# A two-layer vision model on eight cores: attention's end, the routing front and the experts' loop of layer 0 in another order

## The chip, the cores and the metric

The kernel runs on 8 cores of one Trainium2 chip. Every core works on one of two images (four cores have the same image, each turned by another quarter), so layer 0 is computed four times over and each core writes its own quarter of layer 1's result. There is no exchange between the cores. The time is the device time of the slowest core, in microseconds (us); "before" is 1462.96 us, the median of 3 runs (1462.23 to 1467.34).

## What is computed

The change lies in layer 0 alone. There the reference does this (norms, the convolution and layer 1 left out):

```python
x = x + _L0_conv_ref(_ln_c(x), ...)          # softmax attention over 2304 tokens, 8 heads of 32,
                                             # + 3x3 taps of v, then w_proj and b_proj
t = _to_tokens(x)                            # 2304 tokens of 256 numbers
t = t + _L0_ffn_ref(_ln_t(t), ...)
# _L0_ffn_ref: 8 experts of 256 -> 1024 -> 256, the best two for each token
logits = xt @ Wr + br
top_p, top_idx = jax.lax.top_k(softmax(logits), 2)
weights = top_p / top_p.sum(axis=-1, keepdims=True)
xn = (xt - mu) * jax.lax.rsqrt(var + LN_EPS)
xe = xn[None, :, :] * ln_g[:, None, :] + ln_b[:, None, :]
h = gelu(einsum('end,edh->enh', xe, W1) + b1[:, None, :])
y = einsum('enh,ehd->end', h, W2) + b2[:, None, :]
out = (weights[:, :, None] * y[top_idx]).sum(axis=1)
```

## The kernel before

The program is a row of blocks. In each block the five engines run their own lists and wait for each other by semaphores; at its end GpSimd drains what it has in flight, and a barrier holds all engines. At a block's start SyncE clears the semaphores of the block before, one instruction each. Three blocks matter here.

**Attention** (`softmax_attention`) goes through 18 units (2 groups of 4 heads, 9 units of 256 queries). GpSimd adds pairs of probability tiles (L1016), divides a unit's result (L994), adds the tap products (L989) and splits the experts' weights into two 16-bit parts (L1000). After the last unit VectorE divides it (L950, L953), and then GpSimd adds the taps of the second group to the output in 12 bands of 192 tokens (`add_taps`, L975); the last unit's 256 queries lie in the last two bands.

**The front** (`norm_route`) works on 9 chunks of 256 tokens. TensorE multiplies by w_proj (`outputs`) and turns a chunk (`turn`); VectorE adds (`add`), takes statistics (`stats`, `invert`); ScalarE roots and normalises; GpSimd adds b_proj (`bias`, L1869, 18 pieces) and makes the 16-bit remainder (`low`, L1874). `normalise(c)` waits for `low(c-2)`, whose buffer it takes. The chunks are routed in two batches (chunks 0 to 5, and 6 to 8): `choose` finds the two experts of each token, `ranks` counts, `split_place` turns a rank into a row and a column of a table, `share_out` makes the two weights, `make_lows` and `make_cols` write one-hots (`low_hot` 128 wide, `col_hot` 144 wide, one of each for a tile of 128 tokens and a choice), `enter` multiplies them into a table of tokens by slot, `tile_owners` finds the expert of each of 26 tiles, `tile_columns` and `tile_rows` the rows to gather. The early batch's `col_hot` are GpSimd's, in 3 pieces of 8. SyncE stores the normalised rows with their 8 expert weights in DRAM (`x_tok`, L1565), once for each batch. GpSimd then gathers two experts' weight blocks (`ask_block`, L1921) and the rows of three tiles (`ask_rows`, L1929).

**The experts** (`sorted_experts`) take 26 tiles: 17 wide ones of 256 slots and 9 narrow ones of 128, mostly in the order wide, narrow, wide. Each tile has a weight block of 128 x 4364 numbers (2.23 MB) in a ring of four. For a tile j TensorE does turn(j+1), the hidden products of j (8 groups, L153 to L155), and the output products of j-1 (L2034 to L2036). ScalarE takes 8 gelus and 8 copies (L2074, L2080), VectorE 8 remainders (L2122). Then ScalarE takes x of the next tile (`take_x`, L2062, L2063), which needs the next tile's block, as its gain and shift lie there; VectorE makes its remainder (`low_x`, L2089), then takes y of tile j-1 (`take_y`, L2112). GpSimd scatters y with an add into DRAM (L1990, one DMA for each 128 slots) and behind it asks for the block of tile j+3 in the place that j-1 leaves (L1921).

## Time and profile before

| | us |
|---|---|
| median of 3 runs | 1462.96 |
| the profiled execution | 1465.5 |
| its longest core (core 5) | 1463.5 |
| the next (core 7) | 1460.9 |
| end of attention: last probabilities to the block's end (core 5) | 676 to 691.9 |
| the front (core 5) | 691.9 to 781.1 |
| the experts (core 5) | 781.1 to 1065.6 |

All traces below are of core 5. A row of the order of time gives the start in us, how long it took, the engine, the line, the operation, what was written from what, and how many like it were merged; in brackets stands how long the engine was idle before it and who ended that. A DMA is shown at its issue; the time to its landing is another view. Matmuls are pipelined, so TensorE's durations overlap.

### The profile page before, as it was taken

How to read it: one execution, taken by the hardware profiler on the slowest of the kernel's cores; microseconds unless marked ns; L12 is line 12 of the kernel's file. 1: busy time of each engine (PE TensorE's matmuls, PEld its weight loads, DVE VectorE, ACT ScalarE, POOL GpSimd, SP SyncE). 2: the span in 40 equal slices, each digit the busy share in tenths (PEclk: the TensorE clock that was granted, in tenths of full speed). 3: DMA queues.
4: the chain of work that ended last, by engine and by line, in shares of the span. 5: the costliest groups of instructions: out<-in, count | busy, mean ns of one | idle time of the engine just before them, and what ended most of it. 6: DMA issues, size and time to landing. Idle time of an engine off the chain costs nothing. (4 is left out here: it accounts for less than half of the span.)

```text
span 1463.5 us, 48093 instructions; the slowest of 8 cores (1446.5 to 1463.5 us)
## 1 busy us (share of the span) xinstructions
PE 1217.0 (83%) x20945; PEld 958.7 (66%) x20945; DVE 888.7 (61%) x1766; ACT 835.2 (57%) x1410; POOL 847.2 (58%) x604
## 2 busy tenths in 40 slices
PE   5868999999999999996724989999667498698697
PEld 4542579867876776674624878888555287586566
DVE  3427878778887787861672554555346645366468
ACT  3321577777777788775514777777416435353134
POOL 3023369878878888896652555455223399930154
PEclk8885999999999999998866999999967799899779
DMA  4249222224222332220045799999352642621030
GB/s 122 87 147 227 53 70 73 70 76 123 73 74 70 100 103 73 70 64 35 9 160 182 222 271 264 275 244 274 87 136 74 185 101 56 141 61 32 1 102 31
DMA packets 90179, 168.90 MB, mean 115 GB/s; under 512 B 11816, under 2 KB 76080, under 8 KB 84336
## 3 DMA queue, kind: packets, MB, share of 16 engines
q1 hardware_dynamic: 77968, 96.28, 23.7%
q0 software_dynamic: 12000, 69.55, 16.7%
q8 instruction: 164, 2.69, 0.8%
q14 instruction: 47, 0.39, 0.1%
HBM read 124.71 MB, written 42.08 MB: 114 GB/s over the span
## 5 line engine op out<-in xcount | busy, mean ns | idle before, releaser
L933 DVE TENSOR_REDUCE part_max<-m_ps 128x1 f32<-128x512 f32 (+1 forms) x720 | 417.8, 632 | 123.0 <-PE m_ps L767 121.3
L906 ACT ACTIVATE prob<-s_ps 128x1024 f32<-128x1024 f32 x324 | 330.1, 1024 | 122.0 <-PE s_ps L786 120.3
L1016 POOL TENSOR_TENSOR prob<-prob 128x1024 f32<-128x1024 f32 x108 | 256.3, 2379 | 126.8 <-ACT prob L906 101.1
L767 PE MATMUL m_ps<-ks,qs 96*32 96x512 f16 (+1 forms) x2880 | 278.8, 374 | 16.7 <-DMA ks<-qk_scratch 13.0
L786 PE MATMUL s_ps<-qs,ks 128*32 128x256 f16 x5184 | 228.8, 275 | 17.8 <-ACT prob L906 10.2
L798 PE MATMUL acc_ps<-prob,vs 128*32 128x256 f32 x2592 | 226.4, 383 | 1.7 <-issue 1.3
L786 PEld LDWEIGHTS s_ps<-qs,ks 128*32 128x32 f16 x5184 | 173.9, 97 | 63.9 <-ACT prob L906 14.1
L767 PEld LDWEIGHTS m_ps<-ks,qs 96*32 96x32 f16 x2880 | 109.0, 97 | 55.9 <-DVE part_max L933 25.5
L1990 POOL DMA_INDIRECT acc_scratch<-y,row_of x43 | 70.2, 1631 | 126.3 <-DVE parts L2098 74.1
L798 PEld LDWEIGHTS acc_ps<-prob,vs 128*32 128x32 f32 x2592 | 105.2, 110 | 44.7 <-ACT taken_sb L851 6.4
L2122 DVE TENSOR_TENSOR hl<-h,hh 128x256 f16<-128x256 f32 (+1 forms) x208 | 78.8, 379 | 79.8 <-ACT hh L2080 79.8
L1276 ACT ACTIVATE kept<-s_ps 128x768 f32<-128x768 f32 x90 | 72.9, 811 | 94.1 <-PE s_ps L1205 94.1
L1306 DVE TENSOR_SCALAR kept<-s_ps 128x768 f32<-128x768 f32 x90 | 86.0, 956 | 65.2 <-PE s_ps L1205 65.2
L153 PE MATMUL h_ps<-x,w 128*128 128x256 f16 (+1 forms) x416 | 102.7, 261 | 23.0 <-DVE x L2089 20.7
L2074 ACT ACTIVATE h<-h_ps,w 128x256 f32<-128x256 f32 (+1 forms) x208 | 88.2, 424 | 57.3 <-PE h_ps L155 56.6
L1205 PE MATMUL s_ps<-qs,ks 124*32 124x192 f16 x2880 | 107.8, 251 | 12.6 <-issue 8.5
L1220 PE MATMUL acc_ps<-kept,vs 128*32 128x192 f32 x1440 | 107.3, 335 | 10.0 <-issue 9.2
L1205 PEld LDWEIGHTS s_ps<-qs,ks 124*32 124x32 f16 x2880 | 86.5, 98 | 26.0 <-issue 14.3
L154 PE MATMUL h_ps<-x,w 128*128 128x256 f16 (+1 forms) x416 | 102.3, 260 | 0.0
L155 PE MATMUL h_ps<-x,w 128*128 128x256 f16 (+1 forms) x416 | 102.3, 260 | 0.0
L2034 PE MATMUL y_ps<-w,hh 128*128 128x256 f16 x344 | 93.8, 273 | 0.0
L2036 PE MATMUL y_ps<-w,hl 128*128 128x256 f16 x344 | 93.8, 273 | 0.0
(322 smaller groups left out, 2601.3 us busy)
## 6 DMA issues: line engine op xcount, KB each, us to landing
raw<-in_L_ffn_W SPq DMA_DIRECT2D x16, 1024.0 KB, 9.5
w_scratch<-parts SPq DMA_DIRECT2D x16, 1024.0 KB, 5.4
ks<-in_penalties SPq DMA_DIRECT2D x12, 504.0 KB
ks<-qk_scratch SPq DMA_DIRECT2D x9, 576.0 KB, 10.0
v_scratch<-v_tok SPq DMA_DIRECT2D x12, 384.0 KB, 3.0
w_in<-in_L_ffn_w SPq DMA_DIRECT2D x16, 256.0 KB, 3.1
qs<-qk_scratch SPq DMA_DIRECT2D x54, 64.0 KB, 7.0
ks<-qk_scratch SPq DMA_DIRECT2D x24, 144.0 KB, 4.8
```

Source lines behind the costliest of these rows:

```text
L153: pe.matmul(out, w_hi, x_hi, start=first, stop=False)
L154: pe.matmul(out, w_hi, x_lo, start=False, stop=False)
L155: return pe.matmul(out, w_lo, x_hi, start=False, stop=last)
L767: mm = pe.matmul(m_ps[quarter * HD:(quarter + 1) * HD, n % BANKS, 0:size], qs[unit % Q_RING][0:3 * HD, h, first:first + HD], ks[unit // Q_ ...
L786: mm = pe.matmul(s_ps[i % 2][quarter * HD:(quarter + 1) * HD, h], ks[unit // Q_UNITS][:, h, first:first + HD], qs[unit % Q_RING][:, h], st ...
L798: mm = pe.matmul(acc_ps[h * HD:(h + 1) * HD, 0:QB], vs[unit // Q_UNITS][:, kt, h * HD:(h + 1) * HD], prob[:, i % PROBS, h], start=kt == 0, ...
L906: act.activation(prob[:, i % PROBS], s_ps[i % 2][:], ACT.Exp, scale=SCALE).then_inc(weighed, 1)
L933: dve.tensor_reduce(part_max[:, b, h * Q_TILES + tile, run:run + 1], m_ps[:, n % BANKS, 0:KEY_RUNS[run][1]], AX.X, ALU.max).then_inc(item_ ...
L1016: pool.tensor_tensor(prob2[:, pair % 2], prob[:, i % PROBS], prob[:, (i + 1) % PROBS], ALU.add).then_inc(paired, 1)
L1205: mm = pe.matmul(out.rearrange("p (b t) -> p b t", b=OWN_ROWS // BAND), ks[p % 2][:, h, key:key + CELL], queries_of(qs[g][:, h], block), s ...
L1220: mm = pe.matmul(acc_ps[h * HD:(h + 1) * HD, p % 2, 0:QUERIES], vs[g][:, row * CELLS + col, h * HD:(h + 1) * HD], kept[:, n % KEPT, h], st ...
L2034: pe.matmul(out, hh[:, b, m, tok], w2(j % W_RING, 0, m), start=m == 0, stop=False)
```

## The change

1. Attention: 10 of the 12 bands of the second group are added as soon as the unit before the last has been divided, 2 after the last. b_proj is added in attention, one piece of 256 tokens behind each unit's last pair of probabilities.
2. Front: b_proj is gone from GpSimd's list. The rows are stored chunk by chunk, and the 8 weights of each row in a store of their own for each batch. `low_hot` is written for a whole batch by one VectorE instruction for each of the two choices, and the token number is multiplied into `col_hot` instead. GpSimd does two of its three pieces of `col_hot` right behind `low(5)`, then `low(6)` to `low(8)`. VectorE does `share_out` of the last batch ahead of `tile_owners`. GpSimd asks for one block, then the front ends; the rows of three tiles and three blocks are asked for in the experts' block.
3. Experts: x of the next tile is taken behind the fourth of the eight gelus, its remainder behind VectorE's fourth remainder.
4. Front and experts end without GpSimd's drain. The waits for all scatters and stores stay.

```diff
-            def add_taps(tile, quarter):
+            def add_taps(tile, bands, units):
...
-                pool.wait_ge(divided, Q_UNITS * (tile + 1))
+                pool.wait_ge(divided, Q_UNITS * tile + units)
...
                 if slot == 5:
+                    x = x_cm[:, tile, unit_in * QB:(unit_in + 1) * QB]
+                    pool.tensor_scalar(x, x, b_proj[:, tile:tile + 1], None, ALU.add).then_inc(biased, 1)
...
-            for quarter in range(4):
-                add_taps(CT - 1, quarter)
+            full = (Q_UNITS - 1) * QB // BAND_TOKENS
+            add_taps(CT - 1, range(full), Q_UNITS - 1)
+            add_taps(CT - 1, range(full, BANDS), Q_UNITS)
...
-    def block(self):
+    def block(self, gathers=False):
...
-        with self.nc.Block() as block:
+        with self.nc.Block(no_gpsimd_drain=gathers) as block:
...
+            for c in range(NCH):
+                sp.wait_ge(n_ready, c + 1)
+                sp.wait_ge(low_ready, c + 1)
+                sp.dma_start(x_tok[c * CH:(c + 1) * CH, 0:C].rearrange("(t p) c -> p t c", p=P),
+                             rows[:, c * PAIR:(c + 1) * PAIR, 0:C]).then_inc(stored, 16)
+                for b in range(LAST):
+                    if last_of[b] == c - 1:
+                        store_notes(b)
+            store_notes(LAST)
...
+                for s in range(2):
+                    done = dve.tensor_tensor(low_hot[:, s, tiles], counting[:, 0:P].unsqueeze(1).broadcast_to(size),
+                                             low32[:, s, tiles].unsqueeze(2).broadcast_to(size), ALU.is_equal)
...
+            share_out(LAST)
             tile_owners()
-            share_out(LAST)
...
-            bias(0)
             pool.memset(spare[:], 0.0).then_inc(spare_set, 1)
-            for c in range(1, NCH):
-                bias(c)
             for c in range(NCH):
                 low(c)
                 for b in range(LAST):
-                    if last_of[b] == c - 1:
+                    if last_of[b] == c:
                         note(b)
-                    if last_of[b] < c and c - last_of[b] <= EARLY_PIECES:
-                        make_cols(b, c - last_of[b] - 1)
+                        make_cols(b, range(2))
+                    if c == NCH - 1:
+                        note(LAST)
+                        make_cols(b, range(2, EARLY_PIECES))
             pool.wait_ge(w_row_ready, 1)
+            pool.wait_ge(stored, 16 * (NCH + len(BATCHES)))
             ask_block(pool, w, w_in, w_dram, w_row, 0)
-            note(LAST)
-            for j in range(1, W_AHEAD):
-                ask_block(pool, w, w_in, w_dram, w_row, j)
-            pool.wait_ge(row_ready, 1)
-            pool.wait_ge(spare_stored, 16)
-            pool.wait_ge(stored, 16 * len(BATCHES))
-            for j in range(ROW_AHEAD):
-                ask_rows(pool, x_rows, rows_in, x_tok, row_of, j)
...
+            for j in range(ROW_AHEAD):
+                ask_rows(pool, x_rows, rows_in, x_tok, row_of, j)
+            for j in range(1, W_RING):
                 ask_block(pool, w, w_in, w_dram, w_row, j)
...
-                if j + 1 < TILES:
-                    take_x(j + 1)
+                    if m == NEXT_AFTER and j + 1 < TILES:
+                        take_x(j + 1)
...
-                if j + 1 < TILES:
-                    low_x(j + 1)
+                    if m == NEXT_AFTER and j + 1 < TILES:
+                        low_x(j + 1)
```

GpSimd's list from the front's remainders (`rows<-n`) to its first ask before the change (the three rows ahead of the first `col_hot` are the notes, a token's two weights):

```order
L1874 TENSOR_TENSOR rows<-n_190,rows 128x2x256 x7
L1884 TENSOR_TENSOR rows<-part,other 128x12x8
L1892 TENSOR_SCALAR col_hot<-counting,col_214 128x144 x8
L1874 TENSOR_TENSOR rows<-n_190,rows 128x2x256
L1892 TENSOR_SCALAR col_hot<-counting,col_214 128x144 x8
L1874 TENSOR_TENSOR rows<-n_190,rows 128x2x256
L1892 TENSOR_SCALAR col_hot<-counting,col_214 128x144 x8
L1921 DMA w<-w_scratch,w_row 128x4364
```

After it, where `sort_numbers` holds the token numbers:

```order
L1884 TENSOR_TENSOR rows<-n_191,rows 128x2x256 x6
L1894 TENSOR_TENSOR rows<-part,other 128x12x8
L1903 TENSOR_SCALAR col_hot<-counting,col_215,sort_numbers 128x144 x16
L1884 TENSOR_TENSOR rows<-n_191,rows 128x2x256 x3
L1894 TENSOR_TENSOR rows<-part,other 128x6x8
L1903 TENSOR_SCALAR col_hot<-counting,col_215,sort_numbers 128x144 x8
```

What moved: 16 `col_hot` stand in one run ahead of the last three remainders, 8 behind them. `low(6)`, on which `normalise(8)` waits, stood ahead of all 24 before.

GpSimd's list from its first ask for a block to its first scatter, before the change (the front ends between the five row gathers and the two blocks):

```order
L1921 DMA w<-w_scratch,w_row 128x4364
L1921 DMA w<-w_scratch,w_row 128x4364
L1929 DMA x_rows<-x_tok,row_of 128x264 x5
L1921 DMA w<-w_scratch,w_row 128x4364 x2
L1929 DMA x_rows<-x_tok,row_of 128x264 x3
L1990 DMA acc_scratch<-y,row_of 2560x256 x2
```

And after, where the front ends behind the first block:

```order
L1925 DMA w<-w_scratch,w_row 128x4364
L1933 DMA x_rows<-x_tok,row_of 128x264 x5
L1925 DMA w<-w_scratch,w_row 128x4364 x3
L1933 DMA x_rows<-x_tok,row_of 128x264 x3
L1997 DMA acc_scratch<-y,row_of 2560x256 x2
```

The row gathers stand behind the front's barrier now, and blocks 1 to 3 behind them; block 1 was asked for inside the front before.

ScalarE's list at the end of the first tile before (`h` is a gelu, `hh` its copy, `x` the next tile's input), where x stands behind the eighth gelu and the next tile's gelus (128x128) follow:

```order
L2074 ACTIVATE h_286<-h_ps,w 128x256
L2080 ACTIVATE hh<-h_286 128x256
L2062 ACTIVATE x_284<-x_ps,w 128x128
L2063 ACTIVATE x<-x_ps,w 128x128
L2062 ACTIVATE x_284<-x_ps,w 128x128
L2063 ACTIVATE x<-x_ps,w 128x128
L2074 ACTIVATE h_286<-h_ps,w 128x128
L2080 ACTIVATE hh<-h_286 128x128
```

And in the middle of the first tile after, where x stands behind the fourth gelu and four more of the same tile (128x256) follow:

```order
L2081 ACTIVATE h_286<-h_ps,w 128x256
L2087 ACTIVATE hh<-h_286 128x256
L2069 ACTIVATE x_284<-x_ps,w 128x128
L2070 ACTIVATE x<-x_ps,w 128x128
L2069 ACTIVATE x_284<-x_ps,w 128x128
L2070 ACTIVATE x<-x_ps,w 128x128
L2081 ACTIVATE h_286<-h_ps,w 128x256
L2087 ACTIVATE hh<-h_286 128x256
```

What moved is x with its wait for the next block: half a tile earlier, and ahead of gelus five to eight.

## Rows read from the trace of the kernel before

**Rows 1.** Three tiles of the experts: busy time (x count) by engine, clock, DMA share, GB/s
```profile
core 5: us, PE busy (x) PEld busy (x) DVE busy (x) ACT busy (x) POOL busy (x), PEclk, DMA share, GB/s
835.29:865.27 29.98, 27.90 (x288) 24.92 (x285) 15.34 (x44) 22.52 (x60) 16.24 (x13) 1.00 0.94 272
```

**Rows 2.** GpSimd (POOL) in order of time, attention's end and the front's start
```profile
633.93 2.37 POOL L1016 TENSOR_TENSOR prob<-prob 128x1024 f32<-128x1024 f32 x1 [1.67 <-ACT prob L906]
...
673.64 2.39 POOL L1016 TENSOR_TENSOR prob<-prob 128x1024 f32<-128x1024 f32 x1
...
684.98 6.58 POOL L975 TENSOR_TENSOR out_cm<-out_cm,tap_sum 128x192 f32<-128x192 f32 x12 [8.96 <-DVE out_cm L953]
...
694.30 14.40 POOL L1869 TENSOR_SCALAR x_cm<-x_cm,b_proj 128x256 f32<-128x256 f32 x16
```

**Rows 3.** ScalarE in order of time, third chunk of the front
```profile
709.91 0.56 ACT L1659 ACTIVATE n<-t_ps,shift_back,rstd 128x256 f32<-128x256 f32 x1 [2.66 <-POOL rows L1874]
```

**Rows 4.** VectorE in order of time, second half of the front
```profile
729.68 5.75 DVE L1761 TENSOR_SCALAR low_hot<-counting,low,sort_numbers 128x128 f16<-128x128 f16 x24
...
745.92 0.17 DVE L1775 COPY counts<-rank_ps 128x8 f32<-128x8 f32 x1 [0.97 <-PE rank_ps L1606]
...
756.64 2.09 DVE L1769 TENSOR_SCALAR col_hot<-counting,col 128x144 f16<-128x144 f16 x12
...
763.94 0.19 DVE L1834 CAST row_of<-unit 128x52 int32<-128x52 f32 x1
```

**Rows 5.** GpSimd in order of time, the front's one-hots and its gathers
```profile
731.00 5.25 POOL L1892 TENSOR_SCALAR col_hot<-counting,col 128x144 f16<-128x144 f16 x8
...
746.05 1.15 POOL L1874 TENSOR_TENSOR rows<-n,rows 128x512 f16<-128x512 f32 x1
...
772.90 0.95 POOL L1929 DMA_INDIRECT x_rows<-x_tok,row_of  x1 [17.10 <-DMA x_tok<-rows]
```

**Rows 6.** SyncE's queue and TensorE, from the front's last store into the experts
```profile
754.66 0.36 SPq L1565 DMA_DIRECT2D x_tok<-rows  x1
...
781.14 1.44 PE L2009 MATMUL x_ps<-ident,x_rows 128*128 128x128 f16 x12 [18.05 <-PEq L113]
```

**Rows 7.** Experts, 800 to 1040: TensorE's waits for x (us in all, how many, mean)
```profile
PE h_ps L153 <- DVE x L2089: 15.1, 8, 2.0
```

**Rows 8.** Experts in order of time: VectorE's split rhythm in a wide and a narrow tile
```profile
790.46 0.42 DVE L2122 TENSOR_TENSOR hl<-h,hh 128x256 f16<-128x256 f32 x1 [0.39 <-ACT hh L2080]
...
800.30 0.29 DVE L2122 TENSOR_TENSOR hl<-h,hh 128x128 f16<-128x128 f32 x1 [0.31 <-ACT hh L2080]
```

**Rows 9.** Experts: VectorE's y, GpSimd's scatters and asks, ScalarE's take of x
```profile
865.03 0.88 DVE L2112 SCALAR_TENSOR_TENSOR y<-y_ps,slot_weight,bias 128x256 f32<-128x256 f32 x2 [0.56 <-PE y_ps L2036]
...
866.18 1.61 POOL L1990 DMA_INDIRECT acc_scratch<-y,row_of  x1 [2.91 <-DVE parts L2098]
870.10 1.00 POOL L1921 DMA_INDIRECT w<-w_scratch,w_row  x1 [0.27 <-issue]
...
872.95 0.56 ACT L2062 ACTIVATE x<-x_ps,w 128x256 f32<-128x256 f32 x1 [0.16 <-DMA w<-w_scratch,w_row]
...
876.28 1.62 POOL L1990 DMA_INDIRECT acc_scratch<-y,row_of  x1 [2.58 <-DVE parts L2098]
```

**Rows 10.** Issue to landing: the 26 expert blocks (L1921), then the 43 row gathers (L1929)
```profile
DMA to landing us min/median/max: 9.8/11.3/15.6
...
DMA to landing us min/median/max: 2.7/9.6/14.8
```

**Rows 11.** The experts' end: last scatter, next stage's loads, next stage's start
```profile
1054.67 1.56 POOL L1990 DMA_INDIRECT acc_scratch<-y,row_of  x1 [3.03 <-DMA acc_scratch<-y,row_of]
...
1065.60 3.82 SPq L2319 DMA_DIRECT2D acc<-acc_scratch  x6
...
1082.16 1.28 ACT L302 ACT_TABLE_LOAD   x1 [38.17 <-PEq L113]
...
1083.06 0.34 SPq L198 DMA_DIRECT2D spread_valid<-in_spread_valid  x1
```

More of the change, by code:

```diff
@@ L969, in _ @@
         def _(pool):
-            def add_taps(tile, quarter):
+            def add_taps(tile, bands, units):
                 pool.wait_ge(tap_step, (tile + 1) * (TAP_CHUNKS - TAP_PARTS))
-                pool.wait_ge(divided, Q_UNITS * (tile + 1))
-                for band in range(quarter * BANDS // 4, (quarter + 1) * BANDS // 4):
+                pool.wait_ge(divided, Q_UNITS * tile + units)
+                for band in bands:
                     part = by_cell(out_cm[:, tile * N:(tile + 1) * N], band)
@@ L1023, in _ @@
                 if unit == Q_UNITS and slot == 5:
-                    for quarter in range(4):
-                        add_taps(0, quarter)
+                    add_taps(0, range(BANDS), Q_UNITS)
                 if slot == 5 and 1 <= unit <= PREPARED:
@@ L1032, in _ @@
                             add_product(tile, n)
-            for quarter in range(4):
-                add_taps(CT - 1, quarter)
+            full = (Q_UNITS - 1) * QB // BAND_TOKENS
+            add_taps(CT - 1, range(full), Q_UNITS - 1)
+            add_taps(CT - 1, range(full, BANDS), Q_UNITS)
 TILE_ROWS, TILE_TOP = 16, -8
@@ L1548, in norm_route @@
          selected, looked_up, w_row_ready, row_ready, sqrt_loaded) = (core.sem(n) for n in names)
-        block = ctx.enter_context(core.block())
+        block = ctx.enter_context(core.block(gathers=True))
         halves16 = rows[:, :, 0:C].bitcast(F16)
@@ L1865, in _ @@
         def _(pool):
-            def bias(c):
-                for m in range(CT):
-                    x = x_cm[:, m, c * CH:(c + 1) * CH]
-                    pool.tensor_scalar(x, x, b_proj[:, m:m + 1], None, ALU.add).then_inc(biased, 1)
             def low(c):
@@ L1958, in sorted_experts @@
         (turned, x_high, x_ready, h_made, h_ready, h_hi, h_split, y_made, y_ready, parts_ready, weight_ready, bias_ready) = (core.sem(n) for n in names)
-        block = ctx.enter_context(core.block())
+        block = ctx.enter_context(core.block(gathers=True))
         halves16 = x_rows[:, :, :, 0:C].bitcast(F16)
```

58 lines of the change are left out of this document (30 added, 28 removed).

## The prediction, made before the changed kernel ran

> **What bounds the kernel now.** I read the windows of the experts first, since that stage is the longest here and has the most even pattern. Three tiles take 29.98 us, with TensorE busy for 27.90 of them at the full granted clock [rows 1]: TensorE sets the pace, and about 2.0 us are lost. The table of waits says where: eight times TensorE waits 2.0 us for VectorE's remainder of x [rows 7]. Behind it stands `take_x`, which ScalarE starts 0.16 us after a weight block landed [rows 9]; blocks need 11.3 us from issue (median, 9.8 to 15.6) [rows 10]. The blocks thus come just in time. Next, in order of time, attention's end, the front and the experts' end, where stages are short and every wait is on the path: GpSimd idles 8.96 us for VectorE's last division and then adds 12 bands in 6.58 [rows 2]; ScalarE's third chunk waits 2.66 for GpSimd [rows 3]; row numbers are ready at 764.13 [rows 4], but GpSimd waits until 772.90 for the stored rows (17.10 us idle) [rows 5], and TensorE starts at 781.14 [rows 6]; behind the last scatter (1054.67) the next loads go at 1065.60 [rows 11].
>
> **Attention's end: -5.4.** GpSimd's last pair add ends at 676.03. One band costs 6.58/12 = 0.55 [rows 2]. The last bias piece (14.40/16 = 0.90) and ten bands (5.5) are over at 682.4, under the wait for the division (684.98); two bands are left, so 10 x 0.55 = 5.5 leave the path, 0.1 kept for one more wait: -5.4. The other 17 bias pieces lie in attention. Cover: GpSimd waits 1.67 for ScalarE ahead of a pair add in a unit [rows 2], more than a piece's 0.90. I take 0; the bound where the cover fails in one unit of five is 17 x 0.90 / 5 = +3.
>
> **Front: -14.1.** Times count from the front's start at 691.9. Row numbers:
> - Without the 14.4 us of bias ahead of `low`, ScalarE's wait of 2.66 [rows 3] goes; the chain from VectorE's next add takes part of it back: -2.1.
> - `low_hot` of the early batch is 24 instructions, 5.75 us [rows 4]. After, it is two of 1536 elements. From 256 to 128 elements a VectorE instruction falls from 0.42 to 0.29 [rows 8], 1.0 us for 1000 elements and 0.16 fixed: 1.7 each, 3.5 for both: -2.2. For the late batch 12/24 of it, 2.9, against 2 x 0.93 = 1.9, so -0.9; and its 12 `col_hot` have a multiplication more (2.09 to 12 x 0.24, the price of the two-operation `low_hot`, = 2.9): +0.8. `share_out` leaves the stretch behind `tile_owners`: -0.6.
> - Given back: `low(6)` stands behind 16 `col_hot` now. `low_hot` began at 37.8, hence 35.7 after; notes 1.2, 16 x 5.25/8 = 10.5 [rows 5], `low(6)` 1.15 [rows 5]: 48.5. Then `normalise(8)` (four of 0.56 that overlap [rows 3], 1.9), ScalarE's table load (1.28 [rows 11]) and 0.2: 51.9. VectorE comes to `share_out(LAST)`, which waits for that, at 745.92 - 691.9 - 0.97 [rows 4] - 2.1 - 2.2 = 48.7. Stall: +3.2.
>
> Sum -2.1 - 2.2 - 0.1 - 0.6 + 3.2 = -1.8: ready at 72.2 - 1.8 = 70.4. The first row gather was issued at 81.0 [rows 5], because the one store of the last three chunks with their weights, issued at 754.66 [rows 6], landed 17.5 us later (DMA view; the idle time ends there). Chunk by chunk the stores are early but for the last weights, so the row numbers release the front's end. With 0.3 for the barrier and 0.4 to the first instruction (at the next stage's start ScalarE begins 0.9 ahead of SyncE's last clear [rows 11], so GpSimd need not wait for the clears) the first gather goes at 71.1: -9.9. If it waits for them, the bound is +1.5. From first gather to TensorE 781.14 - 772.90 = 8.24: five gathers of 1.2 (0.95 shown [rows 5], the rest between them) and the drain and barrier of 2.2 behind. After, tile 0 needs two gathers (2.4) and a landing of 2.7 (the quickest; this queue is empty [rows 10]), less an overlap of 1.1: 4.0, so -4.2. TensorE starts at 81.0 - 9.9 + 4.0 = 75.1 instead of 89.2: **-14.1**.
>
> **The experts' end: -4.8.** The last scatter at 1054.67 is issued by 1056.2 and lands about 3 later (the wait ahead of it for its forerunner is 3.03), at 1059.3; the loads go at 1065.60 [rows 11]: 6.3. A barrier and 12 clears (8 take 0.9 at the next stage, so 1.4) explain 1.5; the drain is 4.8, and it goes. Bounds: 3 and 6.
>
> **The experts' loop: +7.** Before, the wait for the block stands behind the eighth gelu: a late block delays only the next tile. After, it stands behind the fourth, and ahead of gelus five to eight, of the eighth remainder, of `take_y`, of the scatter and so of the ask for a further block. Thus landing and asking close a ring: the block of tile j+3 is asked for behind y of j-1 in tile j, and must have landed in mid-tile of j+2. Its length in ScalarE's and VectorE's rhythm: a gelu and remainder pair is 0.42 + 0.39 = 0.81 in a wide tile and 0.60 in a narrow one [rows 8]. From landing to ask: x 1.8 (two copies of 0.56, remainder, first product; 1.4 if narrow), four pairs 3.24 (2.4), tail 0.45 (0.4), y 1.15 (0.7 if narrow: 0.88 for two [rows 9] plus hand-over), scatter to ask 870.10 - 866.18 = 3.92, or 1.62 + 0.27 = 1.89 for one scatter [rows 9]. For wide, narrow, wide that is 8.1, 10.2 and 9.7, 28.0 in all. Each turn of the ring advances two tiles, so three tiles take half of 28.0 + 3L, L being the landing: 14.0 + 1.5L. With L = 11.3 [rows 10]: 30.95; with the quarter less that other cores show, 11.1: 30.65. I take 30.8 against 29.98: 0.8 x 22/3 = 6 for 22 tiles in the ring's beat. At L = 10.7 the ring is even with now, at 9.4 it reaches TensorE's 28. Block 1, asked for behind the barrier, lands at 77 + 11.3 = 88, some 4 us after tile 0's middle, of which later tiles regain 3: +1. Together +7. Bounds: -15 (TensorE never waits: 8 x (28.1 - 30.0)) and +20 (L = 13).
>
> The Trainium skill has a rule that speaks for the lower bound: in "DMA: Bandwidth & Descriptors", Specifications, a core's share of HBM is about 358 GB/s. By it a block of 2.23 MB would land in 6.2 us, the ring would take 23.3 and TensorE alone would bind at 28. The trace shows 11.3 from issue and 272 GB/s on the mean, so the row decides.
>
> **Sum.** -5.4 - 14.1 - 4.8 + 7 = -17.3 against the profiled execution's 1465.5 gives 1448.2. That execution was 2.5 above the median of the runs; against the median the forecast is 1446.
>
> **Rivals.**
> - *The ring does not bind.* Three tiles fall to 28.1, 15 less instead of 7 more: 1446 - 22 = 1424; with half of it 1435. For it: TensorE's only regular wait is for x, 2.0 us, and x comes 4 us earlier. Against: the block was there only 0.16 us before [rows 9]. 0.2, 1424 to 1437.
> - *The ring is worse.* A late block now holds the products as well, transfers bunch, and L goes to 12.3 or more: three tiles 32.5, +18: 1457. Speaks for it: DMA is busy for 0.94 of the time [rows 1] and landings reach 15.6 [rows 10]. 0.15, 1452 to 1461.
> - *GpSimd's `col_hot` with two operations* costs more, on the other side of no change. One with one operation is 0.66 [rows 5]; no row has one with two. Bounds: 0.66 and, from VectorE's 0.24 against 0.17 for the same pair of forms [rows 4], 1.4 times, 0.9; the far end is two passes, 1.3. All 24 stand between the early choice and the table, so a price higher by d costs up to 24d: 0.9 costs 6, 1.37 all 17, and from 1.68 on the kernel is slower by over 0.5%. 0.07.
> - *The small store of the weights.* 2304 pieces of 32 bytes go alone now. Its last part can go at about 58, behind notes and nine larger stores. If it took 17.5 us as the store of before, it would land at 75.5, the first ask (1.2) would come behind it and the gather at 77.4 instead of 71.1, less 1 that the clears hide: +5, 1451. 0.08, within the main case's range.
>
> The Trainium skill speaks to the last but one: "GPSIMD Engine Reference", 3.1, says that up to two operations for an element the body is bound by its ports, so the second would be free; no run has shown it yet. It leaves the sum as it is.
>
> **How the numbers follow.** Main case 1446, 1437 to 1453, with 0.5. Range: the ring that does not bind reaches down to 1424; leaving out a tenth there gives 1428; upward 1458 leaves out a tenth. A difference of 0.5% (7.3 us) is about what a measurement of this kernel tells from none. Faster (below 1455.6): the main case, the free ring, half of the worse ring and most of the small store's, 0.8. Within: 0.13. Slower (above 1470.3): `col_hot` beyond 1.68 or a ring at L = 14, 0.07.
>
> **What would show it.** In the profile after: ten bands, then two, with 0.6 behind the division; TensorE's first product of the experts 75 behind the front's start; a wait of about 3 of VectorE for ScalarE ahead of `share_out` of the last batch; GpSimd's `col_hot` at 0.66; ScalarE's waits for the block ahead of `take_x` of about 1 to 2 in most tiles, and three tiles in 30.8; the gap from last scatter to loads below 6. The prediction is wrong above all if ScalarE does not wait there (then 1424 to 1435), or if the front's barrier opens late for a store.

## The result, and the profile after

The changed kernel takes 1444.22 us (median of 4, 1441.46 to 1454.01) against 1464.42 for the kernel before (4, 1462.23 to 1467.34): a ratio of 0.988 (95% interval 0.985 to 0.992; the quotient of the two medians is 0.986). It is faster by some 1.2%, which is small but beyond its interval. Forecast were 1446 and a range of 1428 to 1458. Medians, means over executions and ratios here and below leave out slow executions, in most of which one die was granted a lower clock than the other.

The total is near the forecast, but two of its terms are not: they missed in opposite directions. The traces of all eight cores give each stage by the first or last instruction that bounds it (the last pair add and last band of attention, the first product of the experts, the last scatter, the first load behind it). Means over the eight cores, in us:

| stage | before | after | change | forecast | core 5 alone |
|---|---|---|---|---|---|
| attention to the last pair add | 671.3 | 668.5 | -2.8 | 0 | -12.2 |
| from there to attention's end | 15.5 | 10.1 | -5.4 | -5.4 | -5.4 |
| the front, to TensorE's first turn | 90.0 | 83.1 | -6.9 | -14.1 | -7.2 |
| experts, to the last scatter | 272.6 | 274.7 | +2.1 | +7 | -2.2 |
| last scatter to the loads | 10.9 | 5.9 | -5.0 | -4.8 | -5.8 |
| all behind it | 396.0 | 394.2 | -1.8 | 0 | -4.5 |

The first and the last row hold stages that the change hardly touches, and 4.6 us of the gain stand there. Over the profiled executions of all kernels below the first lies between 664.2 and 671.3 on the mean, so its 2.8 can't be put down to the change. The last is 396.0 and 396.6 in the two kernels without the change and 392.9 to 395.3 in the twelve with it, so up to 2 us there may belong to the change; no run tells by what. The profiled execution took 1454.01, the longest of the four; its slowest core is core 0 (1452.2), while core 5, which was read before, takes 1426.1. Rows of after are of core 5 here, so that they stand against those shown before.

GpSimd at attention's end, in order of time (start, duration, and in brackets the idle time before it with its releaser), to be held against [rows 2]:

```profile
663.83 0.91 POOL L1030 TENSOR_SCALAR x_cm<-x_cm,b_proj 128x256 f32<-128x256 f32 x1
664.72 5.54 POOL L975 TENSOR_TENSOR out_cm<-out_cm,tap_sum 128x192 f32<-128x192 f32 x10
672.80 1.13 POOL L975 TENSOR_TENSOR out_cm<-out_cm,tap_sum 128x192 f32<-128x192 f32 x2 [2.53 <-DVE out_cm L953]
674.25 0.54 POOL L1907 MEMSET spare<- 128x528 f32 x1 [0.31 <-POOLq L113]
```

Ten bands now fill the wait for the division, which falls from 8.96 to 2.53, and two are left behind it.

GpSimd in the front, against [rows 5]:

```profile
710.26 1.80 POOL L1891 TENSOR_TENSOR part<-hot,shares 128x96 f32<-128x96 f32 x1 [6.43 <-DVE odds L1768]
712.02 1.86 POOL L1892 TENSOR_TENSOR other<-hot,odds 128x96 f32<-128x96 f32 x1
713.96 0.39 POOL L1894 TENSOR_TENSOR rows<-part,other 128x96 f32<-128x96 f32 x1
714.33 13.28 POOL L1903 TENSOR_SCALAR col_hot<-counting,col,sort_numbers 128x144 f16<-128x144 f16 x16
727.58 2.26 POOL L1884 TENSOR_TENSOR rows<-n,rows 128x512 f16<-128x512 f32 x2
...
733.98 8.32 POOL L1903 TENSOR_SCALAR col_hot<-counting,col,sort_numbers 128x144 f16<-128x144 f16 x8
742.49 1.22 POOL L1925 DMA_INDIRECT w<-w_scratch,w_row  x1 [0.19 <-issue]
752.25 0.97 POOL L1933 DMA_INDIRECT x_rows<-x_tok,row_of  x1 [8.54 <-POOLq L113]
```

VectorE in the same stretch, against [rows 4]:

```profile
710.09 3.57 DVE L1775 TENSOR_TENSOR low_hot<-counting,low 128x1536 f16<-128x1536 f16 x2
732.40 0.17 DVE L1766 TENSOR_SCALAR shares<-odds 128x6 f32<-128x6 f32 x1 [9.76 <-ACT odds L1685]
...
739.80 1.83 DVE L1775 TENSOR_TENSOR low_hot<-counting,low 128x768 f16<-128x768 f16 x2
741.54 2.88 DVE L1783 TENSOR_SCALAR col_hot<-counting,col,sort_numbers 128x144 f16<-128x144 f16 x12
751.03 0.19 DVE L1849 CAST row_of<-unit 128x52 int32<-128x52 f32 x1
```

And ScalarE, which normalises the last chunk and then takes the exponential of the last batch:

```profile
728.82 0.56 ACT L1669 ACTIVATE n<-t_ps,shift_back,rstd 128x256 f32<-128x256 f32 x1 [10.36 <-POOL rows L1884]
...
732.18 0.19 ACT L1685 ACTIVATE odds<-odds 128x6 f32<-128x6 f32 x1
```

The chain is to be read across the three: GpSimd's 16 `col_hot` end at 727.6, then `low(6)`; ScalarE has waited 10.36 us for it; VectorE has waited 9.76 for ScalarE. The first two notes take 1.80 and 1.86 us, and they lie exactly beside VectorE's two long `low_hot` (710.09 to 713.66).

The experts, against [rows 1]: three tiles, from x of tile 9 to x of tile 12:

```profile
core 5: us, PE busy (x) PEld busy (x) DVE busy (x) ACT busy (x) POOL busy (x), PEclk, DMA share, GB/s
847.57:877.29 29.72, 28.66 (x287) 24.50 (x285) 14.95 (x43) 22.77 (x60) 15.97 (x14) 1.00 1.00 272
```

The waits from 790 to 1020, against [rows 7] (us in all, how many, the longest one; in [rows 7] too the third number is the longest, and the mean is 1.9):

```profile
ACT x L2069 <- DMA w<-w_scratch,w_row: 19.8, 18, 2.1
...
PE h_ps L153 <- DVE x L2096: 1.4, 4, 0.9
```

TensorE's waits for x are gone, from 15.1 to 1.4, and in their place ScalarE waits 18 times for a block, 19.8 in all, where it waited once for 0.2 before:

```profile
ACT x L2062 <- DMA w<-w_scratch,w_row: 0.2, 1, 0.2
```

The blocks themselves (L1925) come sooner than in [rows 10]:

```profile
DMA to landing us min/median/max: 8.9/9.9/14.3
```

And the experts' end, against [rows 11]:

```profile
1027.58 1.55 POOL L1997 DMA_INDIRECT acc_scratch<-y,row_of  x1 [2.98 <-DMA acc_scratch<-y,row_of]
...
1032.67 3.10 SPq L2326 DMA_DIRECT2D acc<-acc_scratch  x6
```

### The profile page after: what moved, and what is told of

It reads as the page before. It is cut to its first block and busy times, and to the rows that moved or that the text cites. A ratio compares the mean times of both kernels' runs of the same rounds, so it can differ in the third digit from the quotient of the medians.

```text
span 1452.2 us, 48070 instructions; the slowest of 8 cores (1426.1 to 1452.2 us)
## 1 busy us (share of the span) xinstructions
PE 1219.8 (84%) x20945; PEld 939.8 (65%) x20945; DVE 882.5 (61%) x1734; ACT 836.0 (58%) x1411; POOL 856.5 (59%) x604
## 5 line engine op out<-in xcount | busy, mean ns | idle before, releaser
L767 PE MATMUL m_ps<-ks,qs 96*32 96x512 f16 (+1 forms) x2880 | 274.9, 376 | 14.9 <-DMA ks<-qk_scratch 12.8
L786 PEld LDWEIGHTS s_ps<-qs,ks 128*32 128x32 f16 x5184 | 170.1, 98 | 67.1 <-ACT prob L906 13.0
L767 PEld LDWEIGHTS m_ps<-ks,qs 96*32 96x32 f16 x2880 | 105.8, 98 | 55.9 <-DVE part_max L933 25.5
L798 PEld LDWEIGHTS acc_ps<-prob,vs 128*32 128x32 f32 x2592 | 101.4, 111 | 47.8 <-ACT taken_sb L851 6.4
L153 PE MATMUL h_ps<-x,w 128*128 128x256 f16 (+1 forms) x416 | 102.2, 259 | 22.5 <-ACT h L2081 10.6
L2129 DVE TENSOR_TENSOR hl<-h,hh 128x256 f16<-128x256 f32 (+1 forms) x208 | 77.4, 378 | 68.2 <-ACT hh L2087 62.8
L1207 PE MATMUL s_ps<-qs,ks 124*32 124x192 f16 x2880 | 105.9, 249 | 14.4 <-issue 10.1
```

The costliest lines, as they stand in the source:

```text
L153: pe.matmul(out, w_hi, x_hi, start=first, stop=False)
L767: mm = pe.matmul(m_ps[quarter * HD:(quarter + 1) * HD, n % BANKS, 0:size], qs[unit % Q_RING][0:3 * HD, h, first:first + HD], ks[unit // Q_ ...
L786: mm = pe.matmul(s_ps[i % 2][quarter * HD:(quarter + 1) * HD, h], ks[unit // Q_UNITS][:, h, first:first + HD], qs[unit % Q_RING][:, h], st ...
L798: mm = pe.matmul(acc_ps[h * HD:(h + 1) * HD, 0:QB], vs[unit // Q_UNITS][:, kt, h * HD:(h + 1) * HD], prob[:, i % PROBS, h], start=kt == 0, ...
L1207: mm = pe.matmul(out.rearrange("p (b t) -> p b t", b=OWN_ROWS // BAND), ks[p % 2][:, h, key:key + CELL], queries_of(qs[g][:, h], block), s ...
```

## The experiments

What each run gave, stage by stage (mean of the eight cores of its profiled execution; for the experts also the shortest and longest core), with "three tiles" as a fifth of the time from x of tile 9 to x of tile 24. The ratio is to the kernel before in the same session. Its median was 1464.4 beside after and 1458.7 to 1463.3 in the four later sessions, so a difference of 3 or 4 us between times of different sessions says nothing. Sessions are: after; x_last to spread; one_spread to before_xmid; one_xlast to ring5; ring5_soft.

| kernel | front | experts | three tiles | last scatter to loads | median | ratio (95%) |
|---|---|---|---|---|---|---|
| before | 90.0 | 272.6 (271.6 to 274.0) | 30.10 | 10.9 | | |
| after | 83.1 | 274.7 (271.3 to 280.4) | 30.18 | 5.9 | 1444.2 | 0.988 (0.985 to 0.992) |
| x_last | 83.8 | 274.1 (271.8 to 277.3) | 29.97 | 5.7 | 1447.4 | 0.990 (0.986 to 0.994) |
| lows_scalar | 80.6 | 280.0 (271.9 to 288.9) | 30.95 | 5.5 | 1451.5 | one run |
| one_op | 77.4 | 277.2 (270.9 to 285.9) | 30.53 | 5.6 | 1449.0 | 0.988 (0.981 to 0.995) |
| spread | 81.2 | 272.6 (270.0 to 276.9) | 29.98 | 5.9 | 1443.2 | 0.987 (0.983 to 0.992) |
| one_spread | 77.4 | 276.5 (270.3 to 284.4) | 30.50 | 5.6 | 1447.1 | 0.989 (0.985 to 0.993) |
| ask_first | 83.9 | 289.1 (284.7 to 294.3) | 31.68 | 5.6 | 1460.4 | 0.997 (0.994 to 1.000) |
| drains | 85.1 | 278.8 (273.5 to 284.0) | 30.87 | 12.0 | 1465.0 | one run |
| before_xmid | 90.1 | 275.8 (267.4 to 284.7) | 30.81 | 11.2 | 1470.6 | 1.002 (0.999 to 1.006) |
| one_xlast | 77.2 | 275.1 (271.9 to 277.7) | 29.98 | 5.4 | 1437.4 | 0.987 (0.984 to 0.991) |
| one_x5 | 77.4 | 265.7 (262.0 to 269.9) | 28.86 | 5.7 | 1436.5 | 0.984 (0.979 to 0.988) |
| ring5 | 77.7 | 268.0 (266.1 to 271.6) | 28.28 | 5.9 | 1435.8 | 0.987 (0.983 to 0.992) |
| ring5_soft | 77.3 | 264.3 (259.7 to 268.1) | 28.39 | 5.3 | 1429.4 | 0.977 (0.974 to 0.980) |

An execution's time varies by some 0.4% either way, and between kernels with the same attention or the same loop those stages differ by some 7 us, so the front is judged by its column. The stage columns come from one execution each, on eight cores.

**x_last: x behind the eighth gelu again.**

```diff
-    NEXT_AFTER = MT // 2 - 1
+    NEXT_AFTER = MT - 1
```

> The changed kernel with x of the next tile behind the eighth gelu again, all else as changed. What is to be told apart is whether x in mid-tile costs or gains. Theory (ring of landing and asking): the changed kernel's three tiles take 29.75 us on core 5 and 30.6 on core 0, against 30.0 when x stands at the tile's end. So here: three tiles 30.0 on every core, TensorE waits 2.0 us for x eight times again, ScalarE hardly waits for a block, experts from first turn to last scatter 273 to 274 us on every core (changed: 271.3 to 280.4, mean 274.7), and the time is 1442 to 1445, within 3 us of the changed kernel's 1444. Rival (x in mid-tile gains as such and something else lengthens the stage, such as blocks asked behind the barrier): experts take 277 or more here and the time is 1447 or more.

Three tiles take 29.96 to 29.98 on every core, TensorE again waits 15 to 17 us in all for x (eight times, 790 to 1020), and the mean of the experts, 274.1, is that of after within 0.6. The single cores lie at 271.8 to 277.3, though, where 273 to 274 was expected on each. The total is 3.2 us above the changed kernel's and thus beyond the 1442 to 1445 expected, even at the rival's 1447, but the two come from different sessions and the ratios (0.990 and 0.988) overlap. The rival's own sign, experts of 277 or more, did not come. So x in mid-tile gained nothing, and between after and x_last it cost nothing on the mean; what it did was to widen the spread between cores.

**lows_scalar: the early `low_hot` in 24 instructions with one tensor input.**

```diff
+                if b < LAST:
+                    for t in range(tiles.start, tiles.stop):
+                        for s in range(2):
+                            done = dve.tensor_scalar(low_hot[:, s, t], counting[:, 0:P], low32[:, s, t:t + 1], None, ALU.is_equal)
+                    done.then_inc(ready, 1)
+                    return
                 for s in range(2):
                     done = dve.tensor_tensor(low_hot...
```

> The changed kernel, but VectorE writes the early batch's low_hot with 24 one-operation instructions of 128 elements instead of two of 1536 with two tensor inputs; GpSimd's col_hot keep their two operations. In the trace of the changed kernel GpSimd's notes take 1.80 and 1.86 us while VectorE's two long instructions run (0.35 each before), and its last col_hot takes 2.39 instead of 0.84 while the late ones run. Theory A (VectorE's instructions with two inputs hold GpSimd off): notes of the early batch 0.35 each again, col_hot 0.84 (their price is the second operation's), the last col_hot still 2.4; low_hot 4.1 instead of 3.6; front 3 us shorter than 83.1 on the mean of cores, time 1441. Theory B (the notes were slow for another reason, such as waiting on the shares): they stay at 1.8, front unchanged at 83.

GpSimd of this kernel, core 5:

```profile
713.58 0.35 POOL L1897 TENSOR_TENSOR part<-hot,shares 128x96 f32<-128x96 f32 x1 [6.42 <-DVE odds L1768]
713.89 0.35 POOL L1898 TENSOR_TENSOR other<-hot,odds 128x96 f32<-128x96 f32 x1
```

The notes cost 0.35 each again, `col_hot` stay at 0.84 and the last one at 2.4, and the front is 2.5 shorter where 3 was expected (`low_hot` took 4.93, not 4.1). Theory A holds. The time of 1451.5 is 10 above the expected 1441: in this one execution the experts took up to 288.9 us on a core. The run changes the number of tensor inputs and the length of VectorE's instructions together, so it does not tell which of the two matters.

**one_op: the token number in the early `low_hot`, one operation on GpSimd.**

```diff
-  done = pool.tensor_scalar(col_hot[:, s, t], counting[:, 0:COLS], col32[:, s, t:t + 1], token_at[:, t:t + 1], ALU.is_equal, ALU.mult)
+  done = pool.tensor_scalar(col_hot[:, s, t], counting[:, 0:COLS], col32[:, s, t:t + 1], None, ALU.is_equal)
```

and `low_hot` as in lows_scalar, with `token_at[:, t:t + 1]` and `ALU.mult` in it.

> The changed kernel, but for the early batch the token number is multiplied into low_hot by VectorE, as before (24 instructions, 5.75 us), and GpSimd's col_hot have one operation. Order of all else as changed. Theory A (second operation costs GpSimd 0.20 for each): col_hot 0.64 again, notes 0.35, low(6) about 6 us earlier, VectorE's wait ahead of share_out of the last batch 9.8 down to about 2; front 75 to 76 on the mean of cores instead of 83.1, time 1437. Theory B (GpSimd's col_hot are dearer because of where they stand, beside VectorE's work): they stay at 0.84, and the front loses only the 3 us of the notes: 80 to 81, time 1441.

All `col_hot` of GpSimd in after, core 5 (min/median/max in ns, first and last start):

```profile
L1903 POOL TENSOR_SCALAR col_hot<-counting,col,sort_numbers x24: 833/841/2397, 714.3 to 739.9; 128x144 f16<-128x144 f16 x24
```

And in one_op, core 5:

```profile
L1910 POOL TENSOR_SCALAR col_hot<-counting,col x24: 635/638/690, 723.8 to 745.9; 128x144 f16<-128x144 f16 x24
```

The order is the same, the second operation (with its operand) is gone from GpSimd's instruction, and each costs 0.64 instead of 0.84, which was also the price in lows_scalar. The 2.4 us of the last one in after, which began at 739.9 beside VectorE's late `low_hot` (739.80), is gone too, since here it is done earlier. VectorE's wait ahead of `share_out` is 0.27, the front 77.4: theory A, 1.4 short of its 76. What is missing stands in VectorE's list beside GpSimd's `low(6)` and `low(7)`, core 5:

```profile
734.00 2.26 POOL L1891 TENSOR_TENSOR rows<-n,rows 128x512 f16<-128x512 f32 x2
...
734.30 2.02 DVE L1739 TENSOR_TENSOR work<-logits,top 128x48 f32<-128x48 f32 x1
```

The same instruction on VectorE takes 0.21 in spread. The next one like it takes 0.91 beside `low(8)`. So the holding works the other way too, and here it costs VectorE 2.5 us. In the changed kernel VectorE was idle while these `low` ran.

The time did not follow: 1449.0 instead of 1437, and in the profiled execution the experts took 277.2. The mean over the eight cores varies less than the slowest of them. Over its three executions it is 1432.4 here, and 1436.6 over the five of x_last in the same session: 4 us less where the front is 6.4 shorter.

**spread: the pieces of `col_hot` behind `low(6)`, `low(7)` and `low(8)`.**

```diff
-                    if last_of[b] == c:
-                        note(b)
-                        make_cols(b, range(2))
-                    if c == NCH - 1:
-                        note(LAST)
-                        make_cols(b, range(2, EARLY_PIECES))
+                    if last_of[b] == c:
+                        note(b)
+                    if last_of[b] < c and c - last_of[b] <= EARLY_PIECES:
+                        make_cols(b, range(c - last_of[b] - 1, c - last_of[b]))
+            note(LAST)
```

> The changed kernel, but GpSimd's three pieces of col_hot stand behind low(6), low(7) and low(8) as before, with two operations as changed; the late notes stand behind the last piece. Theory A (low(6) behind 16 col_hot holds ScalarE and then VectorE's share_out): VectorE's wait ahead of share_out of the last batch falls from 9.8 to under 2, the end of the front then hangs on GpSimd's last col_hot alone; front 78 to 79 instead of 83.1 on the mean, time 1439 to 1440. Theory B (GpSimd's sum of work sets the front, in whatever order): front 82 to 83, time 1443 to 1444.

VectorE of spread, core 5:

```profile
728.43 0.17 DVE L1766 TENSOR_SCALAR shares<-odds 128x6 f32<-128x6 f32 x1 [0.27 <-ACT odds L1685]
```

The wait is gone as theory A says, but only 1.9 us of front are gained, and 81.2 lies between the two theories. GpSimd's list is as long as before, TensorE waits 14.8 us for its last `col_hot` (core 5), and the 9.8 us of stall were largely beside that. Taking one wait away shows the other.

**one_spread: both repairs.** The two diffs together.

> The changed kernel with both repairs of the front: token number in the early low_hot and one-operation col_hot, and GpSimd's pieces behind low(6), low(7), low(8). From the early low_hot to the row numbers it was 40.5 us in the changed kernel, 34.9 with the first repair, 38.0 with the second. Theory (now VectorE's own list is the chain: no wait ahead of share_out, GpSimd done 8 us before it is asked for): 33.1, front 75.6 on the mean of cores, time 1436 to 1437. Rival (gain of the second is only had where GpSimd is late): front 77.4 as with the first alone.

77.4, as with the first alone: the rival holds. With one operation VectorE hardly waited any more, so there was little left for the order to give, and VectorE is held by `low` here as well: on core 5 its 24 `low_hot` take 6.65 instead of 5.77, and a 128x144 `over` that begins at 736.77, beside a `low` from 736.71, takes 1.25 instead of 0.31.

**drains: GpSimd's drain at both ends again.**

```diff
-        block = ctx.enter_context(core.block(gathers=True))
+        block = ctx.enter_context(core.block())
```

> The changed kernel with GpSimd's drain at the end of the front and of the experts, as before. Theory (the drain itself costs 4.8 at the experts' end): from the last scatter to the loads 10.9 again instead of 5.9; at the front's end it adds between the last ask and the first gather only where GpSimd has not finished it before the row numbers are ready: its last ask ends some 8 us before the first gather in the changed kernel, so the drain is hidden and the front grows by 0 to 1. Time 1449. Rival (the drain is nearly free and the 5 us came from SyncE's semaphores): the gap stays near 6.

From last scatter to loads 12.0 against 5.9: the drain costs 5 to 6 us there, and the rival fell. The front grew by 2.0 on the mean, where 0 to 1 was expected; with fronts of 82.3 to 85.1 on single cores of after, this run alone does not settle how much of it is the drain. The time was expected at 1449 and came out at 1465.0 in its single execution, in which the experts took 278.8.

**before_xmid: x in mid-tile in the kernel before.** In `sorted_experts`, `take_x` and `low_x` moved from behind the loop over m to `if m == MT // 2 - 1 and j + 1 < TILES`.

> The kernel before with x in mid-tile alone. Theory (ring): three tiles 30 to 31 with L of 10 to 11.3, a spread between cores of some 5 us where the kernel before has 2.4 (271.6 to 274.0); experts 273 to 279, mean 275, and the time the same to +4 us of the kernel before. Rival (x in mid-tile is a gain where the first blocks are early): experts 260 to 266, time -8.

Experts 275.8 instead of 272.6, and 17 us between shortest and longest core instead of 2.4, with the first blocks as early as before. On its core 2, one of the longest (284.7):

```profile
ACT x L2062 <- DMA w<-w_scratch,w_row: 8.0, 6, 2.3
```

The same table has five more waits of ScalarE at this line, 17.7 us, for which the trace names no releaser. The mean and the time (1.002, 0 to 4 us more expected) bear out the theory; its spread of 5 was far too small.

**ask_first: the block asked for ahead of the scatters.**

```diff
                 pool.wait_ge(y_ready, halves_before(j + 1))
+                if j + W_RING < TILES:
+                    pool.wait_ge(y_made, halves_before(j + 1))
+                    ask_block(pool, w, w_in, w_dram, w_row, j + W_RING)
                 if j:
                     pool.wait_ge(y_scattered, 16 * halves_before(j))
...
-                if j + W_RING < TILES:
-                    pool.wait_ge(y_made, halves_before(j + 1))
-                    ask_block(pool, w, w_in, w_dram, w_row, j + W_RING)
```

> The changed kernel, but GpSimd asks for the next block ahead of a tile's scatters, as soon as y of the tile is there. This shortens the ring of landing and asking by the scatters that stand between: 1.6 + 3.3 + 3.3 us for wide, narrow, wide, hence 14.0 + 1.5L becomes 9.9 + 1.5L. Theory A (the ring binds, the DMA engines do not): at L = 10 to 11 TensorE becomes the bound, three tiles 28.1 to 28.6 instead of 29.75 (core 5) and 30.6 (core 0); ScalarE's waits for the block ahead of x fall from 20 to 25 us in all to under 5; experts 262 to 266 on the mean of cores instead of 274.7; time 1433. Theory B (the DMA engines, busy for 0.94 of the time and more, are the bound): L grows by what the asking gains, 11 to 13, three tiles stay at 29.5 or more, experts 272 to 276, time 1443.

Both theories fell: 289.1, slower than either. The wait at L2069 for a block is no longer in the table of waits (core 5), but this one is new:

```profile
DVE parts L2105 <- DMA acc_scratch<-y,row_of: 27.0, 18, 3.7
```

The scatters landed 8.5 us after issue (median, core 4) instead of about 5.3 (3.6 to 6.4, core 5 of after; 5.0 on core 4 of the kernel before), and each now stands behind a block of 2.23 MB in the same queue. VectorE may not write the next y but one before a scatter has landed, and waits for it ahead of `weigh`. The DMA engines were busy for 0.81 of the time only, so they were not what bound the stage here; theory B's ground is wrong as well. The order of the kernel, scatter and then ask, is what keeps this wait away.

**The ring itself.** Two runs lengthen its slack without that: five places for blocks, and x behind the sixth gelu. Both have the front of one_op. The runs to compare with are one_xlast, of the same session, and one_op, which has x behind the fourth gelu as ring5 has.

ring5:

```diff
-W_RING = 4
+W_RING = 5
...
             core.end_phase()
+            w.append(core.sb(ctx, "w", [P, W_BLOCK]))
             sorted_experts(core, x_tok, x_rows, rows_in, w, w_in, w_dram, tables, ident16, acc_dram, y_scattered)
```

> The changed kernel with the token number in the early low_hot and one-operation col_hot on GpSimd (front 77.4 on the mean of cores), and five places for weight blocks instead of four; blocks 1 to 4 are asked for at the experts' start, the order of scatter and ask stays. Each turn of the ring of landing and asking now advances three tiles instead of two. Theory A (the ring was what held tiles up): the ring's bound for three tiles falls from 14.0 + 1.5L to (28.0 + 3L)/3, 19.3 at L = 10, so TensorE or the DMA engines set the pace: three tiles 28.1 to 28.8, ScalarE's waits for the block ahead of x under 6 us in all instead of 20 to 29, experts 262 to 267 on every core instead of 270 to 289, time 1425. Theory B (the DMA engines' throughput is the bound, at 0.94 to 0.99 of their time busy): waits stay, L grows to 14 or more, experts 271 to 276, time 1437.

> The same front repair as in ring5, four places, x of the next tile behind the eighth gelu. Theory: front 77.4, experts 272 to 277 on every core with a mean of 274, as with x_last; time 1438, and less spread between executions than with x in mid-tile. Rival: x in mid-tile is no worse once the front is short, so that this is at or above the one with x in mid-tile (1440).

one_x5:

```diff
-    NEXT_AFTER = MT // 2 - 1
+    NEXT_AFTER = MT - 3
```

> As one_xlast, but x of the next tile behind the sixth gelu: the wait for the block comes 1.6 us later in the tile than in the changed kernel, and x is there 1.6 us before the tile's end, by which TensorE's 2.0 us of waiting fall to about 0.4. In the ring two pairs of gelu and remainder fewer stand between landing and asking (1.6, 1.6, 1.2 us: 23.6 + 3L instead of 28.0 + 3L for two turns, three tiles 26.8 to 28.3 at L = 10 to 11). Theory (the ring with its loop length): three tiles 28.8 to 29.3, experts 267 to 271, less than with x behind the fourth or the eighth gelu; time 1434. Rival (DMA throughput is the bound of the stage whatever the order): 272 to 276 as everywhere, time 1438.

ring5, core 0: 30 us of the experts:

```profile
core 0: us, PE busy (x) PEld busy (x) DVE busy (x) ACT busy (x) POOL busy (x), PEclk, DMA share, GB/s
850.00:880.00 30.00, 29.80 (x304) 26.42 (x302) 16.07 (x46) 24.20 (x65) 18.15 (x15) 1.00 0.99 286
```

With a fifth place TensorE is busy for 29.80 of 30 us, three tiles take 28.16 to 28.68 on the cores, and ScalarE's wait for a block is not in the table of waits of core 0 or 5 at all: theory A. The transfer rate rose to 286 GB/s, so the 272 of before were no limit of the DMA engines. That the experts took 268.0, not 262 to 267, is the start: 61 to 66 us from x of tile 1 to x of tile 7 against 58 to 61 in after and 58 to 62 in one_op. Four blocks were under way at once there; ring5_soft tests whether that is why. one_x5 has its remaining waits in this row (core 5), against 19.8 with x behind the fourth gelu:

```profile
ACT x L2075 <- DMA w<-w_scratch,w_row: 1.4, 2, 0.8
```

Three tiles of 28.86 on the mean (28.43 to 29.90), experts 265.7, a little below the 267 to 271 expected: most of the gain comes from two pairs of gelu and remainder fewer in the ring. one_xlast came out as its theory said, with 29.97 or 29.98 on every core.

The times show less of this than the stage does: 1435.8 (ring5, 1425 expected) and 1436.5 (one_x5, 1434 expected) against 1437.4, with ratios that overlap. The time is that of the slowest core. The mean over the cores, over all executions, is 1422.7 (ring5, five executions from 1419 to 1425), 1422.0 (one_x5, four, 1419 to 1424) and 1428.7 (one_xlast, five, 1427 to 1432), so 6 to 7 us are gained on the mean of the cores, and a gain in the time itself is not shown.

**ring5_soft: the fifth block asked for ahead of the first scatter.**

```diff
-            for j in range(1, W_RING):
+            for j in range(1, W_RING - 1):
                 ask_block(pool, w, w_in, w_dram, w_row, j)
...
                 pool.wait_ge(y_ready, halves_before(j + 1))
+                if j == 0:
+                    ask_block(pool, w, w_in, w_dram, w_row, W_RING - 1)
```

> As ring5, but the fifth block is asked for ahead of the first scatter, not at the experts' start. ring5 reached TensorE's bound in the middle (three tiles 28.16 to 28.7), but from x of tile 1 to x of tile 7 it took 62 to 66 us against 58 to 61 in the changed kernel, since four blocks were under way at once at the start. Theory (the crowd at the start costs the 4 us): 58 to 61 again, three tiles 28.2, experts 263 to 265 on the mean of cores instead of 268.0, time 1434 to 1436. Rival (the start is slow for lack of transfer capacity in whatever order): 62 to 66 again, experts 268, time 1438.

Tile 1 to tile 7 took 56 to 62 us, the experts 264.3, and the time is 1429.4 (three executions; 1434 to 1436 expected): 0.977 (0.974 to 0.980), the lowest ratio of all here, and its interval lies below that of the changed kernel. So it was the crowd of blocks that made ring5's start slow.

## Why the prediction was right or wrong

**Attention's end, -5.4: right**, to 0.1 on every core, and its 17 bias pieces inside attention are not to be seen in the 671.3 and 668.5. Ten bands, then two, came as forecast.

**Front, -14.1: wrong by half, measured -6.9** (core 5 -7.2). Core 5, counted from GpSimd's first instruction in the front (674.25), as the forecast counts from 691.9:

| | forecast | measured |
|---|---|---|
| early `low_hot` begins | 35.7 | 35.8 |
| `low(6)` ends | 48.5 | 54.5 |
| VectorE comes to `share_out(LAST)` | 48.7 | 48.4 |
| `share_out(LAST)` begins | 51.9 | 58.2 |
| row numbers ready | 70.4 | 77.0 |
| first gather | 71.1 | 78.0 |
| TensorE's first turn | 75.1 | 82.1 |

What failed is the second line: it is 6.0 late, and the lines below it carry that and at most 1.0 more to the end. The step was "notes 1.2, 16 x 5.25/8 = 10.5". The notes took 4.1 (1.80 + 1.86 and 0.39), +2.9, and lows_scalar shows why. The 16 `col_hot` took 13.28, +2.8, and one_op shows why. The order (`low(6)` behind 16 `col_hot`) had been seen and the stall forecast as 3.2; it was 9.76. The rival on GpSimd's second operation named this price with bounds of 0.66 to 1.3; it was 0.84, and the 16 ahead of `low(6)` cost 2.8 more at that point, so this rival, with a chance of 0.07, came true in part, and the sign "`col_hot` at 0.66" failed. The notes had no rival: that VectorE's edit, forecast as a plain gain of 2.2, could slow the engine beside it was not thought of.

What hung on other parts held: the gathers no longer wait for the stores (1.0 us from row numbers to first gather), first gather to first turn took 4.1 for a forecast 4.0, and the small stores landed 2.0 and 3.1 us after issue, so that rival was empty.

**Experts' end, -4.8: right**, -5.0, and drains shows the cause.

**Experts, +7: the mechanism held, the size did not, +2.1.** The wait moved from TensorE to ScalarE as forecast (18 waits of 1.1 us on the mean), and before_xmid, ring5 and one_x5 show the ring from three sides. The ring's beat was to cost 6 and the late first blocks 1. x_last, which has the late blocks but takes x where the kernel before does, is 1.5 above before, and after is 0.6 above x_last. The mis-sized term is L, the landing of a block. The forecast took 11.3 from core 5 of the kernel before and 11.1 for the others; the other two cores of that trace with recorded landings have medians of 9.9 and 10.5. This is core 4, L1921:

```profile
DMA to landing us min/median/max: 8.7/9.9/15.3
```

After the change it was 9.7 to 10.6 on cores 4 to 7, and 9.9 on core 5. With 9.9 the formula gives 14.0 + 1.5 x 9.9 = 28.9, and 29.75 was measured, so there was a second error, in the formula: it is 0.9 short, and the two errors went opposite ways. A reason for the 0.9 would be that it takes two neighbouring landings as equal, while a late one is paid for and an early one is worth nothing; this was not tested. The upper bound is mis-summed too: by the formula L = 13 costs 26, not 20.

The measured +2.1 is one execution. Seven kernels here have this loop with four places (after, lows_scalar, one_op, spread, one_spread, drains, before_xmid), and on the mean of the cores their experts took 272.6 to 280.0 and their three tiles 29.98 to 30.95 (single cores 29.6 to 32.1). The forecast 30.8 lies within that. Where landings are recorded (23 cores of these kernels), longer landings go with longer tiles: the correlation between the mean landing of blocks 10 to 24 and the time of three tiles is 0.83, with 1.1 us for each us of L where the formula has 1.5. What makes L differ from core to core and from execution to execution was not tried.

The sum was near the truth by luck: the front gave 7 us less and the experts took 5 us less than forecast, and 4.6 us came from stages that were forecast at nothing. The mechanisms at attention's end, at the experts' end and of the ring were right; the prices on GpSimd in the front were not.

## What to carry to other kernels

Where a transfer's landing releases an instruction that stands ahead of the request for a later transfer, write down the ring and its length: an instruction moved forward to close one engine's gap may put all its neighbours into that ring. The move itself gave the experts nothing (274.7 against 274.1). One more place, or the same move two gelus later, took 7 to 9 us from the experts against one_xlast in the profiled executions, and 6 to 7 from the mean of the cores over all executions. When work is moved between two engines, price it at the engine that gets it, and look at what runs beside it: the saved 2.2 us on one engine cost 2.9 on the other. Read by stage over all cores; totals that vary by 0.4% had hidden a front shorter by 5.7 us.

## What the runs showed of the hardware

- GpSimd comes almost to a stop while VectorE runs a long instruction with two tensor inputs in SBUF: notes of 0.35 took 1.80 and 1.86, a `col_hot` of 0.84 took 2.4. Beside VectorE's short instructions of 0.2 to 0.4 us, with one or two inputs, the other 23 `col_hot` took 0.83 to 0.96 (core 5 of after). With 24 short `low_hot` of one tensor input (lows_scalar) the notes took 0.35. The Trainium skill, "GPSIMD Engine Reference", Specifications, says that GpSimd's interfaces to SBUF are shared with VectorE, with contention where a VectorE instruction runs in a 2-port mode or has two SBUF inputs; these rows agree as to two inputs.
- It works the other way as well: a VectorE instruction with two inputs that takes 0.21 alone took 2.02 and 0.91 beside GpSimd's `low`, which has two inputs and takes 1.15 (one_op, core 5).
- A second operation in GpSimd's instruction on 144 elements, with its own scalar operand, costs 0.20 us (0.64 to 0.84). The rule weighed in the prediction (the Trainium skill, "GPSIMD Engine Reference", 3.1: bound by the ports up to two operations) would have made it free; the measurement decides.
- A scatter asked for behind a block of 2.23 MB in GpSimd's queue landed after 8.5 us instead of about 5.3 (ask_first, after).
- GpSimd's drain at the end of the experts costs 5 to 6 us between the last scatter and the next loads (10.9 in before and 12.0 in drains, 5.9 in after).
